# A two-layer graph kernel: the edge network and the scatter on pairs of 512-edge tiles, layer 1's edge weights read from PSUM, edge attributes loaded 1024 bytes to a partition

## The diff under test

Two tiles form a pair (195 pairs, and the last tile alone). A pair's 8 edges of a partition lie together, so a partition loads them as one piece of 1024 bytes, where it loaded 512. Per pair there are two transposes, one copy of 256 columns, first products with 256 columns, one leaky ReLU of 512 columns (two instructions), second products into one bank, and one one-hot matrix of 8 x 128. The message, the sum by target and the addition to the accumulator stay per tile, with semaphores for the even and the odd tile of a pair. In layer 1 ScalarE copies ten tiles' edge weights to PSUM, VectorE multiplies the gathered rows by them into the message buffer, the one-hot matrix is plain, and a slot of the ring is free once that message is made. The norm and the relation products of a finished chunk are now placed after the second and the fourth pair of five, where they stood after the third and the seventh tile of ten. The three-part bias row is spread over eight places by eight small loads instead of one.

```diff
...
@@ -118,17 +116,19 @@
         work = sb("work", [P, NB * F])
         xt_all = work[:, :].rearrange("p (b f) -> p b f", f=F)
         work_i = work[:, :].bitcast(i32)
-        msg = work[:, 0 : 2 * J * F].rearrange("p (r j f) -> p r j f", r=2, j=J)
-        at_w = 2 * J * F
-        onehot_x = work[:, at_w : at_w + J * P].rearrange("p (j n) -> p j n", j=J)
-        at_w += J * P
-        onehot = work[:, at_w : at_w + AHEAD * J * P].rearrange("p (r j n) -> p r j n", r=AHEAD, j=J)
-        at_w += AHEAD * J * P
+        onehot_x = work[:, 0 : J * P].rearrange("p (j n) -> p j n", j=J)
+        at_w = J * P
+        msg = work[:, at_w : at_w + 2 * V * J * F].rearrange("p (r q f) -> p r q f", r=2, f=F)
+        at_w += 2 * V * J * F
+        onehot = work[:, at_w : at_w + 2 * V * J * P].rearrange("p (r q n) -> p r q n", r=2, n=P)
+        at_w += 2 * V * J * P
         rel_terms = work[0:F, 0 : R * F].rearrange("p (r f) -> p r f", r=R)
         deviation, squares = (
             work[:, at_w + k * CH * F : at_w + (k + 1) * CH * F].rearrange("p (b f) -> p b f", f=F) for k in range(2)
         )
-        assert at_w + 2 * CH * F <= NB * F - P
+        at_w += 2 * CH * F
+        xT = work[0:F, at_w : at_w + 2 * P].rearrange("p (r n) -> p r n", r=2)
+        assert at_w + 2 * P <= NB * F - P
...
@@ -274,16 +276,16 @@
         low_ready = sem("low_ready")
         hid_ready = sem("hid_ready")
         mm2_done = sem("mm2_done")
-        msg_ready = sem("msg_ready")
-        hot_ready = sem("hot_ready")
-        tile_done = sem("tile_done")
+        msg_ready = [[sem(f"msg_ready{l}_{v}") for v in range(V)] for l in range(2)]
+        weights_staged = sem("weights_staged")
         rel_moved = [sem(f"rel_moved{l}") for l in range(2)]
         copies_begun = sem("copies_begun")
         norms_begun = sem("norms_begun")
         products_begun = sem("products_begun")
         loads_begun = sem("loads_begun")
-        scattered = [sem(f"scattered{l}") for l in range(2)]
-        added = [sem(f"added{l}") for l in range(2)]
+        scattered = [[sem(f"scattered{l}_{v}") for v in range(V)] for l in range(2)]
+        added = [[sem(f"added{l}_{v}") for v in range(V)] for l in range(2)]
+        half_done = [sem(f"half_done{l}") for l in range(2)]
         x_onehot_ready = [sem(f"x_onehot_ready{l}") for l in range(2)]
...
-        NORM_AFTER = 2
-        TABLE_AFTER = 6
+        NORM_AFTER = 1
+        TABLE_AFTER = 3
         FIRST = 4
         CUT = 28
...
             def layer0_loads():
                 sp.reg_mov(done, 0)
-                with sp.Fori(0, BODIES - 1) as i:
+                with sp.Fori(0, LOOPS - 1) as i:
                     for h in range(2):
-                        sp.wait_ge(transposed, i * BODY + (h + 1) * GROUP)
+                        sp.wait_ge(transposed, i * TURN + (h + 1) * HALF)
                         load_attr(h, i * 2 + (2 + h))
-                    next_chunk(sp, done, limit, i, store_rel)
-                sp.wait_ge(transposed, (BODIES - 1) * BODY + GROUP)
+                        next_chunk(sp, done, limit, i * 2 + h, store_rel)
+                sp.wait_ge(transposed, (BODIES - 2) * HALF)
+                load_attr(0, BODIES - 1)
+                next_chunk(sp, done, limit, BODIES - 3, store_rel)
+                sp.wait_ge(transposed, (BODIES - 1) * HALF)
                 load_attr_tail()
+                next_chunk(sp, done, limit, BODIES - 2, store_rel)
...
-                sp.dma_start(
-                    src_ix[:, h * GROUP : (h + 1) * GROUP, :], grouped(src)[h]
-                ).then_inc(src_first, 16)
                 load_attr(h, h)
             for n, a in enumerate((dst, src, edge_type, weight_flat)):
                 load_list(n, a)
@@ -454,7 +457,8 @@
                 node_table[(NB - 2) * P :, :].rearrange("(b p) f -> p b f", p=P), xt_all[:, NB - 2 :, :]
             ).then_inc(table_ready, 16)
             sp.wait_ge(s_b2e, 1)
-            sp.dma_start(b2e_3[:], b2e_parts[:].rearrange("o t j f -> o t (j f)")).then_inc(s_b2e3, 16)
+            for q in range(V * J):
+                sp.dma_start(b2e_3[:, q * F : (q + 1) * F], b2e_parts[:, :, :]).then_inc(s_b2e3, 16)
...
                 n = P if t < FULL else TAIL_P
                 for j in range(J):
                     nc.gpsimd.indirect_dma_start(
-                        rows[0:n, slot_of(t), j, :], None, table,
+                        rows[0:n, t % BODY, j, :], None, table,
                         bass.IndirectOffsetOnAxis(ap=lists[0:n, t, j : j + 1], axis=0),
-                    ).then_inc(gathered[l][slot_of(t)], 16)
+                    ).then_inc(gathered[l][t % BODY], 16)
             for l in range(2):
                 ready, count = ((table_ready, 16 * NODE_STORES), (table2_ready, 16 * (CHUNKS - 1 + CH)))[l]
...
+            def count(p):
+                return lead
+            def edge_copy(p):
+                w = width(p) * P
+                act.wait_ge(transposed, p + 1 if is_fixed(p) else count(p))
+                if width(p) == V:
+                    nc.scalar.copy(
+                        attrT[:, :].rearrange("k (t q c) -> k c t q", t=V, c=V),
+                        ps_T[:, 0:w].rearrange("k (c t q) -> k c t q", t=V, c=V),
+                    ).then_inc(attr_copied, 1)
+                else:
+                    nc.scalar.copy(attrT[:, 0:w], ps_T[:, 0:w]).then_inc(attr_copied, 1)
+            def edge_lower(p):
+                act.wait_ge(mm1_done, p + 1 + MM1_LEAD if is_fixed(p) else count(p))
                 nc.scalar.activation(
-                    low[:, 0, :], ps_z[:, 0 : 2 * P], ACT.Identity, bias=b1e_low[:], scale=SLOPE
+                    low_pair, ps_z[:, :], ACT.Identity, bias=b1e_low[:], scale=SLOPE
                 ).then_inc(low_ready, 1)
...
+            def step(p):
+                if not is_fixed(p):
+                    edge_lower(p)
+                    edge_copy(p)
+                    act.reg_add(lead, lead, 1)
+                    return
+                if p + 2 <= LAST:
+                    edge_lower(p + 2)
+                if p + 3 <= LAST:
+                    edge_copy(p + 3)
+            def stage_weights(k, h, n):
+                nc.scalar.copy(
+                    ps_o[h][:, 0 : n * J],
+                    enorm[:, bass.ds(k * BODY, n), :].rearrange("p t j -> p (t j)"),
+                ).then_inc(weights_staged, 1)
             copied, rooted, limit = (act.alloc_register(f"act_{n}") for n in ("copied", "rooted", "limit"))
             tabled = act.alloc_register("act_tabled")
...
+            def half_of_layer0(k, pairs):
+                for u, p in enumerate(pairs):
+                    step(p)
                     if u == NORM_AFTER:
-                        next_chunk(act, rooted, limit, i, roots0)
+                        next_chunk(act, rooted, limit, k, roots0)
                     if u == TABLE_AFTER:
...
-            nc.vector.tensor_copy(control[:, :, 1], ps_span[0][0:1, 0:TILES])
+            first_of, furthest = (bank[0:1, 0:FULL].rearrange("o (q t) -> o q t", t=V) for bank in ps_span)
+            link(nc.vector.tensor_copy(base[:], ps_span[1][:, 0:TILES]))
+            of_pairs = base[0:1, 0:FULL].rearrange("o (q t) -> o q t", t=V)
+            nc.vector.tensor_tensor(control[:, 0:LAST, 0], of_pairs[:, :, 0], of_pairs[:, :, 1], ALU.add)
+            nc.vector.tensor_copy(control[:, 0:LAST, 3], furthest[:, :, 0])
+            nc.vector.tensor_copy(control[:, 0:LAST, 1:3], first_of)
+            nc.vector.tensor_copy(control[:, LAST, 0:1], ps_span[1][0:1, FULL:TILES])
+            nc.vector.tensor_copy(control[:, LAST, 3:4], ps_span[1][0:1, FULL:TILES])
+            link(nc.vector.tensor_copy(control[:, LAST, 1:2], ps_span[0][0:1, FULL:TILES]))
             link(nc.vector.tensor_copy(base[:], ps_span[0][:, 0:TILES]))
...
+            def span_of(p, r):
                 dve.reg_load(
-                    [further[u % 2], window[u % 2]],
-                    control[0:1, bass.ds(tile_of(i, u), 1), :].rearrange("p o v -> p (o v)"),
+                    [further[r]] + window[r][0 : width(p)],
+                    control[0:1, bass.ds(p, 1), 0 : 1 + width(p)].rearrange("p o v -> p (o v)"),
                 )
-            def rel_of(s):
-                return rel[:, bass.ds(s, 1), :].rearrange("p o j -> p (o j)")
-            def one_hot(o, r):
+            def one_hot(o, r, q):
                 return nc.vector.tensor_tensor(
                     o,
-                    iota_ps.rearrange("p (o n) -> p o n", o=1).to_broadcast([P, J, P]),
-                    r.rearrange("p (j o) -> p j o", o=1).to_broadcast([P, J, P]),
+                    iota_ps.rearrange("p (o n) -> p o n", o=1).to_broadcast([P, q, P]),
+                    r.rearrange("p (j o) -> p j o", o=1).to_broadcast([P, q, P]),
                     ALU.is_equal,
                 )
-            def add_window(first, bank):
+            def add_window(first, bank, at):
```

(279 more changed lines are left out.)

276 lines of the change are left out of this document (128 added, 148 removed).

## What the kernel has to compute

```python
# layer 0: node MLP, edge MLP, product, sum by target, residual, two norms
x_t = leaky_relu(x @ W1n + b1n, 0.1) @ W2n + b2n                   # [12500, 64]
e_t = leaky_relu(edge_attr @ W1e + b1e, 0.1) @ W2e + b2e           # [200000, 64] from 32
agg = segment_sum(x_t[src] * e_t * dp_scale, dst, 12500)
x   = layernorm(x + layernorm(x + agg * res_w) * gamma + beta)
# layer 1: eight relations
rel_w = einsum('rb,bio->rio', w_comp, weight)                      # [8, 64, 64]
xw    = einsum('ni,rio->rno', x, rel_w)
agg   = segment_sum(xw[edge_type, src] * edge_weight, dst, 12500)
x     = layernorm(x + relu(agg + h_bias))
```

## The kernel as it stood

| | before |
|---|---|
| median of 3 runs | 4076.67 us (4074.22 to 4076.76) |
| the profiled execution, and its span | 4074.89 us, span 4073.0 us |
| GpSimd busy | 2979.6 us (73%) |
| TensorE matmuls busy / weight loads | 2308.0 us (57%) / 1558.4 us (38%) |
| VectorE busy | 1819.1 us (45%) |
| ScalarE busy | 547.5 us (13%) |
| chain that ended last | GpSimd's gathers 66%, issue 23%, TensorE 6%, VectorE 3% |
| granted TensorE clock, mean | 0.658; near 0.8 in layer 0 (to about 2100 us), 0.5 in layer 1 |
| first gather; last gather of layer 0 | starts at 80.03 us; issued by 2047.6 us |
| first gather of layer 1; last | about 2104.9 us; issued by about 4056.6 us |

### Its profile

The page is one execution under the profiler, slowest core; times in us unless marked ns, Lnnn a source line. Parts: engine busy times, 40 slices in busy tenths (PEclk is TensorE's granted clock), DMA queues, the critical chain, the costliest instruction groups (busy, mean ns, idle before and its releaser), DMA issues.

```text
span 4073.0 us, 43931 instructions
## 1 busy us (share of the span) xinstructions
PE 2308.0 (57%) x8443; PEld 1558.4 (38%) x8444; DVE 1819.1 (45%) x4889; ACT 547.5 (13%) x1305; POOL 2979.6 (73%) x3193
## 2 busy tenths in 40 slices
PE   6866666676676676677654444444444444444444
PEld 6744544445444444454432222222222222222222
DVE  5534434444454555554533333343434444444444
ACT  3211112121222222223310000000000000000000
POOL 3677777777777777777737777777777777777776
PEclk8877777878887888888865555555555555555555
DMA  4111112222221222222211111111111111111111
GB/s 109 38 39 39 39 40 57 42 54 42 57 57 39 57 57 57 57 57 75 55 48 27 27 27 27 27 29 27 29 27 29 29 30 29 30 30 29 30 29 29
DMA packets 201294, 169.10 MB, mean 42 GB/s; under 512 B 84565, under 2 KB 137036, under 8 KB 201060
## 3 DMA queue, kind: packets, MB, share of 16 engines
q0 software_dynamic: 100096, 102.60, 14.3%
q1 hardware_dynamic: 100082, 64.38, 5.2%
q10 hardware_dynamic: 882, 0.13, 0.0%
HBM read 134.80 MB, written 32.10 MB: 41 GB/s over the span
## 4 chain that ended last, share of the span: by engine, by line
POOL 66%; issue 23%; PE 6%; DVE 3%; DMA 1%; DVEq 1%; ACT 0%; ACTq 0%; POOLq 0%; SPq 0%
POOL rows L522 66%; PE ps_agg L1187 1%; PE ps_fin L1262 1%; PE ps_o L1090 1%; PE ps_o L1179 1%; PE ps_agg L1262 1%; PE ps_z L1167 0%; DMA rows<-rel_table,row_ix 0%; PE ps_T L1251 0%; PE ps_z L1082 0%; DVEq L844 0%; PE ps_x L1082 0%; DVE hid L918 0%; PE ps_o L1129 0%; DMA dp_c<-in_L_gnn_dp_scale_dram 0%
## 5 line engine op out<-in xcount | busy, mean ns | idle before, releaser
L522 POOL DMA_INDIRECT rows<-rel_table,row_ix x1564 | 1475.4, 943 | 533.6 <-issue 474.5
L522 POOL DMA_INDIRECT rows<-node_table,acc x1524 | 1438.2, 944 | 472.9 <-issue 462.3
L906 DVE TENSOR_SCALAR work<-ps_x,rel,enorm 128x128 f32<-128x128 f32 x1564 | 536.7, 403 | 234.3 <-issue 203.0
L1187 PE MATMUL ps_o<-work,rows 128*128 128x256 f32 x624 | 323.0, 673 | 439.9 <-DMA rows<-rel_table,row_ix 428.3
L1187 PE MATMUL ps_agg<-work,rows 128*128 128x256 f32 x628 | 324.5, 672 | 416.4 <-DMA rows<-rel_table,row_ix 416.4
L1187 PE MATMUL ps_agg<-work 128*128 128x256 f32 x1564 | 525.9, 471 | 23.6 <-ACT acc L641 16.3
L865 DVE TENSOR_TENSOR acc<-acc,ps_agg 64x128 f32 x1096 | 310.3, 283 | 386.5 <-PE ps_agg L1187 363.9
L1175 PE MATMUL ps_o<-b2e,ones 3*128 3x256 bf16 x391 | 120.7, 309 | 566.2 <-DVE hid L918 560.3
L925 DVE TENSOR_TENSOR work<-ps_o,rows 128x256 f32<-128x256 f32 x391 | 164.4, 420 | 545.2 <-DMA rows<-node_table,acc 539.7
L1187 PEld LDWEIGHTS ps_o<-work,rows 128*128 128x128 f32 x624 | 183.4, 324 | 579.5 <-DVE work L906 389.6
L1187 PEld LDWEIGHTS ps_agg<-work,rows 128*128 128x128 f32 x628 | 185.2, 325 | 548.4 <-issue 279.7
(11 more groups left out here) (141 smaller groups left out, 1693.5 us busy)
## 6 DMA issues: line engine op xcount, KB each, us to landing
rows<-rel_table,row_ix POOLq DMA_INDIRECT x1564, 2.4
attr<-in_edge_attr_dram SPq DMA_DIRECT2D x78, 320.0 KB
rows<-node_table,acc POOLq DMA_INDIRECT x1524, 2.4
rel_table<-acc SPq DMA_DIRECT2D x13, 1792.0 KB
node_table<-work SPq DMA_DIRECT2D x24, 128.0 KB, 2.0
out_dram<-x_sb SPq DMA_DIRECT2D x13, 224.0 KB
rel_table<-acc SPq DMA_DIRECT2D x7, 256.0 KB
x_sb<-in_x_dram SPq DMA_DIRECT2D x1, 768.0 KB, 6.5
```

The source lines that it names most:

```text
L522: nc.gpsimd.indirect_dma_start(rows[0:n, slot_of(t), j, :], None, table, bass.IndirectOffsetOnAxis(ap=lists[0:n, t, j : j + 1], axis=0),). ...
L906: last = nc.vector.tensor_scalar(o[:, j, :], iota_ps, r[:, j : j + 1], weights[:, j : j + 1], ALU.is_equal, ALU.mult)
L1187: last = nc.tensor.matmul(bank[:, 0 : 2 * P], data[:, 2 * jj : 2 * jj + 2, :], hot[:, 2 * jj : 2 * jj + 2, :], start=(jj == 0), stop=(jj = ...
```

## Expected

GpSimd's back-to-back gathers were taken to bound the kernel. Start +5.3 us, end of layer 0 +2 and tail +0.5 to 0.7 summed to +8, rounded down a little for overlap: 4083.5 us, 8 times in 10 between 4074 and 4092.

## Timing with the edit

About level: a run takes 0.28% more time than it did.

| | before | after |
|---|---|---|
| median | 4073.17 us (13 runs, 4071.31 to 4076.76) | 4085.26 us (13 runs, 4083.40 to 4087.38) |
| ratio, 95% interval | | 1.0028 [1.0019, 1.0037] |
| the profiled execution, and its span | 4074.89 us, span 4073.0 us | 4085.18 us, span 4083.3 us |

By the medians the change makes the kernel 12.1 us slower, although TensorE's, VectorE's and ScalarE's busy time all fell (VectorE from 1819.1 to 1597.0 us). First the page of the kernel after, busy time by engine, and the groups of the two layers' gathers, of the message (L987) and of the one-hot matrix (L905); the columns behind the count are busy us, mean ns of one, and the idle time ahead of them.

What follows compares the result with a forecast made beforehand.

Steps and rivals of the forecast that it cites:

- What bounds the kernel: Both layers: GpSimd's back-to-back gathers take 3904 of the 4073 us span; work saved on other engines lies off the path.
- The start of layer 0: Wait for the first message: two turns of the double-width edge network add 5.3 us to the 8.8 us wait.
- the second product: Start of layer 0, edge network: one second product of double width before the first message, +1.7 us.
- The end of layer 0: Wait for layer 1's table: last norm and relation products one tile later, about 5 us, less some 3: +2 us.
- the shorter rest: End of layer 0, after the last relation products: a shorter run of instructions gives back some 3 us.
- The tail: End of the kernel: the message in front of the last sum adds 0.5 to 0.7 us.
- The case for no change: Start costs only 3 us, layer 0's shorter end outweighs the shift: 4076 us; within 0.2% was given 0.53.
- The worse case: Mid-layer: TensorE at 1.2 GHz, ring of ten tiles empty after a chunk, 15 us or more; no chance of its own.

## Review

### Why the prediction was right, and where its sizes were off

The forecast was 4083.5 us and the kernel took 4085.26 us. That the two lie 1.8 us apart is in part luck. The forecast counted 6.8 us on the three runs of before known then (median 4076.67 us; the terms sum to 8), and the ten runs that came later brought that median to 4073.17 us. As a change it was 6.8 us forecast and 12.1 us measured. A kernel slower by over 0.2% was given 0.42 and one within 0.2% was given 0.53, so the less likely of the two came.

**What bounds the kernel: right.** GpSimd issues 3128 gathers back to back at 1.25 us each, and the change touches none of them. The work that the change saves (VectorE 222 us, TensorE 74 us, ScalarE 49 us of busy time) lies beside them and gave nothing: the gathers' mean stayed at 944 ns to within 1 ns, and GpSimd's waits for messages behind the first came to 1.2 us. The 1024-byte loads belong to the same kind: with 512-byte pieces in the changed kernel, and 25,000 more packets, it took 4085.8 us (ratio to before 1.0025, and 1.0028 without that edit).

**The start of layer 0: right mechanism, and a total that two errors helped to meet.** The argument was that the first message, for which GpSimd holds the ring, waits for two turns of an edge network that is now twice as wide, +5.3 us. The stretch grew by 5.26 us. Of the terms, the second product was put at 1.7 us and cost 1.07 with its bias row; in return the first transpose stood 0.49 us later against the first gather, and VectorE issued its first one-hot matrix 0.23 us later (0.58 us for 0.35), which no term held. With only the first message moved ahead of the second pair's leaky ReLU, the wait fell from 14.2 to 8.6 us and the kernel by 3.1 us.

**The end of layer 0: right mechanism, too small.** The argument was that the last norm and the relation products stand one tile (5 us) later and that the shorter rest gives 3 back, +2 us. It was +4.7 us. Counted from the last gather, the relation products began 5.7 us later (5 reckoned), the steps from there to the last fold gave 2.5 back (3 reckoned), and the 14 folds of the last chunk took 3.22 us at 1.2 GHz where before they took 1.75 us at 2.4 GHz, a step of 1.5 us that the sum had left out. How much of that last step is the change's is open: in the four kernels profiled with the chunk work at its later place the folds took 3.22 us, with it one pair earlier 3.12 us in one and 1.75 us in another. That the placement and not the width of a pair makes this is shown from both sides: the kernel before, on single tiles, with the same work one tile later waits 62.4 us for the table (57.3 before, 62.0 with the change) and takes 6.1 us more (by its profile 5.1 us in this wait and 3.5 in gathers stretched beside the norm, less 1.6 us ahead of the first gather); the changed kernel with it one pair earlier waits 54.2 us and takes 9.9 us less than with 512-byte pieces alone.

**The tail: right, a little small.** One message stands between the last gather and the last sum. It was put at 0.5 to 0.7 us and the stretch grew by 0.83 us.

**Left out of the sum.** The two long stretches of gathers, taken as unchanged, were 1.05 and 1.53 us longer in the changed kernel's profile. The traces show what moves them: a gather that starts 0.05 to 0.36 us into the norm's squaring, with both operands in SBUF, takes 1.08 to 1.39 us instead of 0.94. The kernel before had two such gathers (0.4 us in all), the changed kernel ten (2.9 us). In layer 1 this follows the placement: the three pair kernels profiled with the norm behind the second pair have six each (1.1 to 1.5 us), the two with it behind the first pair one each (0.2 us), the two kernels on tiles none. In layer 0 pair kernels have four to seven, in either placement.

**The rivals.** The case for no change rested on the start costing only 3 us and the shorter end outweighing the shift; the start cost 5.3 us and the shorter end gave back 2.5 of 5.7 us. The worse case, a ring that runs empty while TensorE is at 1.2 GHz, did not come either: the waits of 1.2 us in mid-layer rule it out, and TensorE's granted clock over the gathers of layer 0 was 0.80 (0.81 before).

**The main cause** of the 12.1 us: the change lengthens the two short stretches in which GpSimd stands still, the wait for the first message by 5.4 us (its edge network is twice as wide; the stretch up to it grew by 5.3 us) and the wait for layer 1's table by 4.7 us (the chunk work is placed one tile later), and saves nothing where GpSimd works. The rest is small: 0.8 us in the tail, 2.6 us in the long stretches of gathers (2.5 of them in gathers stretched beside the norm), and 3.1 us the other way ahead of the first gather, not shown to be the change's; together they make the 10.3 us between the two profiles. With both waits mended, the first message made ahead of the second pair's ReLU and the chunk work one pair earlier, the pair version takes 4074.11 us beside 4075.03 us for the kernel before, ratio 0.9996 [0.9987, 1.0005].

### What to carry to other kernels

Where one engine is busy back to back, cut the span at its instructions and price a change only in the stretches where that engine stands still: the start, the turn between stages, the end. Batching work off that engine saves busy time that nobody waits for, and lengthens the first result, which somebody does. When a loop is regrouped, look at where the side work hung on its step numbers comes to lie against the last steps; one tile's shift cost about as much here as all of the wider start (4.7 and 5.3 us).

### What the runs showed of the hardware

TensorE's clock sets the time of even a short step: 14 small products took 1.75 us at a granted clock of 1.00 and 3.22 us at 0.50. Idle time ahead of them did not by itself say which: they took 3.22 us behind 3.09 busy of 6.6 us with the change, and 1.75 us behind 3.21 busy of 6.5 us with both waits mended. A forecast that takes one of the two levels for such a step carries 1.5 us of doubt.

A gather's time on GpSimd hardly depends on its rows: 0.94 us for 128, and 0.90 us for the last tile's 80. It is stretched by some work of VectorE. In all seven profiles each of the 57 gathers that began 0.05 to 0.36 us into the norm's squaring (a product of 128x448 elements, both operands in SBUF, 0.62 us) ended only 1.43 to 1.45 us after the squaring began, so it took 1.08 to 1.39 us. Those that began up to 0.04 us into it, or 0.47 us and later, took 0.94 to 0.96 us. And while VectorE cast the edge lists from int32 to float32 within SBUF (the first row below, of the kernel before), the gathers beside it took 1.47 and 1.27 us.

```profile
93.04 2.75 DVE L751 CAST acc<-acc 128x1536 f32<-128x1536 int32 x3
93.56 1.47 POOL L522 DMA_INDIRECT rows<-node_table,src_ix  x1 [0.30 <-issue]
95.34 1.27 POOL L522 DMA_INDIRECT rows<-node_table,src_ix  x1 [0.30 <-issue]
```

The Trainium skill (GPSIMD Engine Reference, 1. Specifications) says that GpSimd's SBUF interfaces are shared with VectorE, and names VectorE instructions in a 2-port performance mode or with two SBUF inputs as those that contend. The squaring, with two SBUF inputs, fits that, though the trace shows it only for gathers that begin in the first part of it; whether the casts run in such a mode no row shows, and no run here took either away. The message and the one-hot matrix, which read one operand from PSUM, left the gathers at 0.94 us in all kernels.
